# An attention, MLP, attention kernel: the second attention's inputs prepared during the MLP stage, the MLP's first rows loaded before stage one ends

**Profile.** How to read it: one execution, slowest core, us unless ns; L and a number is a source line. 1 busy time by engine, 2 the same in 40 slices (tenths; PEclk the granted TensorE clock), 3 DMA queues, 4 the chain that set the end, 5 groups by cost and what they waited for, 6 DMA issues and landing times. The chain is left out here.

```text
span 1174.7 us, 27388 instructions
## 1 busy us (share of the span) xinstructions
PE 1085.1 (92%) x8976; PEld 918.0 (78%) x8976; DVE 691.9 (59%) x2683; ACT 648.2 (55%) x2204; POOL 321.9 (27%) x507
## 2 busy tenths in 40 slices
PE   4899999999999998499999999999947999999995
PEld 4788888888888886389898989899935877778773
DVE  3567777777777776472222122122126899999994
ACT  3455555555555555273333333333316999999993
POOL 1133333333333333100000000000000355555556
PEclk8899999999999998699999999999978999999998
DMA  7311111221111100361011011012241122211200
GB/s 264 93 39 48 49 48 47 67 60 61 47 47 47 47 28 10 87 210 55 1 55 54 0 54 54 0 54 72 55 116 57 33 76 78 76 50 64 76 22 28
DMA packets 65357, 71.18 MB, mean 61 GB/s; under 512 B 7057, under 2 KB 41105, under 8 KB 65297
## 3 DMA queue, kind: packets, MB, share of 16 engines
q1 hardware_dynamic: 65296, 70.42, 19.0%
HBM read 49.43 MB, written 20.97 MB: 60 GB/s over the span
## 5 line engine op out<-in xcount | busy, mean ns | idle before, releaser
L689 POOL TENSOR_TENSOR pr<-pr,rec 128x512 f32<-128x512 f32 x128 | 130.5, 1040 | 302.2 <-DVE rec L947 302.2
L1466 ACT ACTIVATE pr<-pr,nmax 128x128 f32<-128x128 f32 x512 | 198.2, 397 | 4.0 <-DVE nmax L1559 4.0
L1906 ACT ACTIVATE g_m<-J,b_part_m 128x256 f32<-128x256 f32 x128 | 60.6, 474 | 218.5 <-PE J L162 218.5
L791 ACT ACTIVATE pr<-pr,nmax 128x256 f32<-128x256 f32 x256 | 126.7, 501 | 3.6 <-DVE nmax L936 3.5
L1559 DVE CUSTOM_DVE_ANT_0 pr<-S,madd 128x128 f32<-128x128 f32 x512 | 114.0, 281 | 1.9 <-issue 1.3
L1883 POOL TENSOR_TENSOR resid_m<-resid_m,b_all_m 128x512 f32<-128x512 f32 x16 | 22.9, 1457 | 325.3 <-DMA resid_m<-in_x 325.3
L1466 ACT ACTIVATION_READ_ACCUMULATOR pr<-pr,nmax 128x1 f32 x512 | 100.7, 197 | 0.0
L936 DVE CUSTOM_DVE_ANT_0 pr<-S,madd 128x256 f32<-128x256 f32 x256 | 92.5, 418 | 7.7 <-PE S L1127 7.6
L162 PE MATMUL J<-nT0hi_m,uphi_m 128*128 128x256 f32 x256 | 73.1, 286 | 9.8 <-DVE uplo_m L150 9.0
L162 PE MATMUL J<-hThi,wkhi 128*128 128x256 f32 x256 | 75.8, 296 | 4.7 <-DVE wvlo L150 4.7
L162 PE MATMUL J<-wqhi,hThi 128*128 128x512 f32 x128 | 56.6, 442 | 18.9 <-DVE hTlo L1516 11.0
(11 more groups left out here) (234 smaller groups left out, 3207.3 us busy)
## 6 DMA issues: line engine op xcount, KB each, us to landing
staged<-in_L_xattn_mlp_w SPq DMA_DIRECT2D x16, 512.0 KB, 4.7
rows<-in_ctx SPq DMA_DIRECT2D x16, 256.0 KB, 2.8
rows<-in_x SPq DMA_DIRECT2D x16, 256.0 KB, 3.1
kept_c<-hThi SPq DMA_DIRECT2D x16, 256.0 KB, 2.6
kept_c<-hTlo SPq DMA_DIRECT2D x16, 256.0 KB, 2.8
kept_n<-n_out SPq DMA_DIRECT2D x16, 256.0 KB, 2.4
n_in<-kept_n SPq DMA_DIRECT2D x16, 256.0 KB, 3.8
resid_m<-in_x SPq DMA_DIRECT2D x16, 256.0 KB, 2.9
```

The costliest lines, as they stand in the source:

```text
L689: pool.tensor_tensor(part, part, by.unsqueeze(2).broadcast_to([P, per_bank, keys]), ALU.mult).then_inc(normed, 1)
L791: last = nc.scalar.activation(part, part, ACT.Exp, bias=nmax[slot][:, at], scale=-1.0, accum_out=den[slot][:, at])
L1466: last = nc.scalar.activation(pr[k][:, i, :], pr[k][:, i, :], ACT.Exp, bias=nmax[k][:, i:i + 1], scale=-1.0, accum_out=den[r][:, at:at + 1])
L1906: nc.scalar.activation(g[slot][:, :], J[j][:, 0:PR], ACT.Gelu_apprx_tanh, bias=b1_part[:, f, :]).then_inc(J_taken[j], 1)
```

**Old kernel.**

| | us |
|---|---|
| median of 3 runs (1174.67 to 1183.6) | 1176.48 |
| the profiled execution | 1176.46 |
| its span | 1174.7 |
| PE busy in the span | 1085.1 |
| DVE, ACT, POOL busy | 691.9, 648.2, 321.9 |
| stage one, about | 0 to 488 |
| middle stage, about | 489 to 861 |
| stage three, about | 861 to 1175 |

**Computes.**

```python
# layer 0: latents x (16,128,512) attend to [ctx ; x], 16 heads of 32
q = x @ q_w + q_b;  k, v = split(concat([ctx, x], 1) @ kv_w + kv_b)
p = softmax(where(mask, q @ k.T / 32, -inf))
n = rmsnorm((p @ v) @ out_w + out_b + x) * postnorm_w
y = gelu(n @ mlp_w1 + mlp_b1) @ mlp_w2 + mlp_b2 + x        # width 512 -> 2048 -> 512
# layer 1: y attends to ctx, 32 query heads and 8 key heads of 16
q = y @ Wq + bq;  k = ctx @ Wk + bk;  v = ctx @ Wv + bv
p = softmax(q @ k.T / 4 + mask1)
out = layernorm((p @ v) @ Wo + bo + y) * gamma + beta
```

**Patch.** Part of it are these places. (1) `handover` issues the two loads of `n_in` before entry 14. (2) The middle stage's `up` weights, the second attention's vectors, masks and first context get their memory at the top; `wq`, `wo` and `wc` of stage three are no longer tiles of their own but columns 0:512, 512:1024 and 1024:1280 of `up`. (3) SP issues the vectors, both masks, the context of entry 0 (`load_ahead`) and four units in the middle stage, behind its weights, the fifth unit behind the store loop. (4) ACT and DVE split the five units in the last pair, at the end of the steps 5, 6, 10, 11 and 12, when PE is done with the columns that are overwritten. (5) Stage three has no weight splits, and SP loads only the context of entry 1 ahead of the periods.

```diff
+        up = [top.enter_context(nc.sbuf_tensor(f"up{h}", [P, KC, FF], F32R)) for h in HALVES]
...
+        wq_1, wo_1, wc_1 = ([t[:, :, cols] for t in up]
+                            for cols in (slice(0, H), slice(H, 2 * H), slice(2 * H, 2 * H + 2 * KW1)))
+        u0 = staging.first[2]
+        late = {u0 + 2: [(whole, wc_1)]}
+        for n in range(2):
+            late[u0 + n] = [(whole, [w_[:, 2 * n:2 * n + 2, :] for w_ in wq_1])]
+            late[u0 + 3 + n] = [(whole, [w_[:, 2 * n:2 * n + 2, :] for w_ in wo_1])]
+
+        def load_ahead(sp):
+            for to, frm in zip(ahead[:4], (bq, bo, gamma, beta)):
+                sp.dma_start(to[:, :], frm.partition_broadcast(P)).then_inc(loaded["consts_loaded"], 16)
+            for n, frm in enumerate((bk, bv)):
+                sp.dma_start(ahead[4][:, n * KW1:(n + 1) * KW1], frm.partition_broadcast(P))\
+                    .then_inc(loaded["consts_loaded"], 16)
+            for s in range(2):
+                sp.dma_start(ahead[5 + s][:, :], add_mask[s, 0]).then_inc(loaded[f"mask_loaded{s}"], 16)
+                sp.wait_ge(sems["c_stored"][s], 32 * (B // 2))
+            for h in range(2):
+                sp.dma_start(cT0[h][:, :, :].bitcast(F32), kept_c[0, h]).then_inc(loaded["c_loaded0"], 16)
...
+            do["handover"]()
             entry(do, B - 2, 0, turned=False)
...
+                def handover():
+                    for s in range(2):
+                        sp.wait_ge(sems["n_stored"][s], 16)
+                        sp.dma_start(n_in[:, :, s * R:(s + 1) * R], kept_n[s]).then_inc(sems["n_loaded"], 16)
...
-                    for s in range(2):
-                        sp.wait_ge(sems["n_stored"][s], 16)
-                        sp.dma_start(n_in[:, :, s * R:(s + 1) * R], kept_n[s]).then_inc(sems["n_loaded"], 16)
...
-                load_context(Entry(0))
-                load_mask(Entry(0))
-                for to, frm in [(bq_all[:, :], q_b), (bc_all[:, 0:KW1], k_b), (bc_all[:, KW1:2 * KW1], v_b),
-                                (bo_all[:, :], o_b), (nw_all[:, :], norm_w), (nb_all[:, :], norm_b)]:
-                    sp.dma_start(to, frm.partition_broadcast(P)).then_inc(consts_loaded, 16)
                 load_context(Entry(1))
-                load_mask(Entry(1))
-                for u in range(u0, end):
-                    if u not in staging.prefetched(2):
-                        staging.load(sp, u)
                 all_periods(sp, period)
...
-                    if b.it is None and b.n == -1:
-                        for u in OUT:
-                            staging.take_hi(nc, act, u, targets[u])
-                for u in QUERY + (CONTEXT,):
-                    staging.take_hi(nc, act, u, targets[u])
...
+                pe.wait_ge(staging.split, staging.splits(len(staging.units)))
                 all_periods(pe, period)
...
+        u_late = staging.first[2]
+        LATE = {5: u_late, 6: u_late + 1, 10: u_late + 2, 11: u_late + 3, 12: u_late + 4}
...
+                load_ahead(sp)
+                for u in staging.prefetched(2):
+                    staging.load(sp, u)
...
-                for u in staging.prefetched(2):
+                for u in range(staging.prefetched(2)[-1] + 1, staging.first[3]):
                     staging.load(sp, u)
...
                         nc.scalar.activation(gs[slot][0][:, :], g[slot][:, :], ACT.Copy).then_inc(g_hi, 1)
+                        if not ahead and f in LATE:
+                            staging.take_hi(nc, act, LATE[f], late[LATE[f]])
```

57 lines of the change are left out of this document (22 added, 35 removed).

**Outcome.** Run time went down by 1.2%.

The changed kernel takes 1163.8 us (median of 4 runs, 1157.34 to 1166.08) against 1177.22 us for the kernel before (4 runs); the ratio is 0.9878, interval 0.9844 to 0.9912. The forecast was 1158.9 us, in a range of 1153.5 to 1166.5. The profiled execution took 1163.32 us, where before it was 1176.46.

A forecast was written before the change was run, and what follows sets the result against it. PE, full at full clock in two long stretches, bounds the kernel, so gains lie in the holes between stages. Terms 3.1 + 9.5 + 5.0 = 17.6 us off 1176.5 give 1158.9 us, range 1153.5 to 1166.5.

The forecast's parts named there:

- The handover: First to middle stage: earlier n_in loads bring the first GELU and what follows forward; 3.1 us, bounds 1.35 and 3.8.
- the second hole: Middle to third stage: with constants resident and no splits ahead, PE's query begins sooner; 9.5 us, bounds 8 and 12.
- Rival C: First boundary: bias, residual and weight loads set the pace, or nothing comes; 1160.7 to 1162 us, chance 0.16.
- The early loads and the five splits: Middle stage: added DMAs fit SP's free time, splits fit ACT's and DVE's idle time in the last pair; cost nothing.
- rival D: Last middle-stage pair: last half of Wo lands too late for its split, so slower; 1179 us if 20 late, chance 0.03.
- The collision of POOL's additions and DVE's splits: Start of middle stage: POOL's residual adds fall on the end of DVE's fourth split and on the fifth; no term.
- The ramp: Start of third stage: without the splits of Wo, Qn waits only for PE's second query; 5.0 us, bounds 0 and 5.1.
- not 5 us shorter: Third stage: the forecast is wrong if first query to the end is not 5 us shorter.
- no gap from exp 2 on: Third stage's start: sign that ACT runs without a gap from exp 2 on.
- Rival A: Second boundary, into the third stage: PE's clock stays up, so the query runs faster; 1155.5 us, chance 0.13.

The follow-up runs named there:

- the second set of runs: The changed kernel measured once more with nothing altered, beside the other runs; 1157.56 us, ratio 0.9835.
- both_back: Changed kernel with vectors, masks, first context and the five weight splits back in stage three, only the earlier n_in loads kept; 1172.68 us, ratio 0.9965.
- no_handover: Changed kernel with the two n_in loads again issued behind the last store of stage one; 1158.88 us, ratio 0.9864.

**Why the prediction was right, and where its sum was off.**

The sign, the bottleneck and four of the five steps held; the sum was 4.2 us too large against the profiled execution's span (17.6 against 13.4). By the stretches of the table the three terms came to 0.16 (2.91 - 2.75), 9.16 and 4.32 us, so that 2.9 of the 4.2 are missing in the first. That the second set of runs has its median, 1157.56, within 1.4 us of the forecast is luck: its profile has 4.9 us back in stage one, which no term of the sum is about.

*The handover (3.1 us).* This is the step that failed. It has two halves. "ACT can start at once", the issue at 492.2 and the GELU near 498.5 were right within 0.5 us: the GELU came 2.63 us sooner, and the part missing is the landing, for which 0.5 us was charged and 0.98 was due (4.43 against 3.45; up to 7.35 in other executions). The second half was the sentence that the first GELU "frees the bank on which PE's unbroken run begins", taken to mean that a run begun sooner ends sooner. In its place: PE began it at half clock, behind 2.77 us of idle time instead of 0.82, and lost 2.75 us; only with fillers, where the clock was equal, did the handover arrive. My bounds of 1.35 and 3.8 were bounds of the start, not of the end; the end's lower bound was 0. The range also added 9.5 for the second hole where that term's own bound was 8; with 8 its lower sum would be 1167.1, not 1165.6. Rival C named 1160.7 to 1162 us for "nothing comes", but by a wait that didn't exist.

*The early loads and the five splits (0).* Right: SP has issued the 22 added DMAs by 533.2 us (535 in the forecast) and issues the last unit at 830.64; the steps are 2.81 us, PE is full, and ACT has no wait for staged data among the last pair's five splits. No run gives rival D anything. The collision of POOL's additions and DVE's splits didn't come either: the additions ran from 494.51 for 3.33 us, beside the fourth split and the start of the fifth, which took 1.22 and 1.26 us.

*The second hole (9.5 us).* Measured 9.16, with PE idle 1.67 us where 1.5 was named. The forecast read it as one wait, for the vectors, with ACT's splits in front. The runs show that it had two covers, one behind the other: without the constants' loads but with the splits, 12.96 - 8.35 = 4.6 us are gained; without the splits but with the loads, nothing (13.15); the last 3.7 us come only with both. A term so made can't be divided between its edits.

*The ramp (5.0 us).* Measured 4.32 in the first profile and 7.17 in the second; by the splits alone 49.81 - 46.34 = 3.5. The mechanism is right (the 4.46 us wait for Qn comes back with the splits); its size was read from one execution as if the clock were given, and it moves by 2.9 us between executions of one kernel. Two of the forecast's own signs bear on this. From its first query to its last res addition the third stage is 4.3 us shorter in the first profile and 5.6 in the second, where "not 5 us shorter" was to count against it; and ACT was to have no gap from exp 2 on, but waits 0.96 us ahead of the inverse.

*Rival A (the clock stays up across the second boundary, 1155.5 us).* It didn't happen by itself: after 1.67 us of idle time the query ran at 0.50 in the changed kernel. With the gap filled it did, and gave 1155.07 us. That this is almost A's number is in part luck, as stage one's last store is at 482.51 there: behind it the kernel is 17.4 us shorter than before, where A wanted 21.0. The argument against it, the 0.70 at 880 us after gaps of 0.9 and 1.5, was sound, and should have been used at the first boundary too. The Trainium skill (TensorE: Matmul & The Clock Gate, The HAM clock gate) says that the gate's activity window is free-running and doesn't start with the kernel, so that the cold part varies from run to run. The two profiles of one kernel agree with that: the same ramp took 45.40 and 42.55 us, with the low clock at different places. So a ramp read from one trace of this kernel is uncertain by some 3 us.

*What stays open.* Why both_back lies 5.2 us below the kernel before in the totals when its stretches say 0.4; stage one's last store falls anywhere from 482.5 to 488.3 us in kernels with equal code up to there, and the profiles don't tell whether an edit shifts how often. For the same reason the runs don't settle whether the handover is worth anything in the median. The handover alone in the kernel before was not tried: as that kernel lays out its tiles it can't be made. Why the landing of the fifth unit scatters by 3 us, and whether the earlier issue itself makes it longer, no run settles.

**What to carry to other kernels.**

A gain at the start of a dense stretch counts only if PE does the stretch at the same clock: look at the granted clock in the window behind the new start, and take 0 as the lower bound when a gap of 2 to 3 us is left ahead of it. Here the clock was at 1.00 behind gaps of 0.8 and 0.95 us, at 0.57 for 4 us behind one of 1.85, and at 0.53 for 6.5 us behind one of 2.77. Where such gaps can't be removed, products that nobody reads, sized to the gap and placed where PE waits for nothing new, kept the clock up here; in one ramp they were worth 3.8 us against the first profile of the same kernel and 0.9 against the second. When executions differ by more than an edit is worth, cut each profile at fixed landmarks and compare stretches.

**What the runs showed that I had not expected.**

- The 357 us of the middle stage behind its third up product came out as 356.9 to 357.3 us in six runs and as 358.5 to 359.8 in the other eight, and none lies between. All six had a clock of 1.00 behind the third up product. Five of them took 356.9 to 357.0; in the sixth, no_handover (357.30), ACT waited 2.32 us for the next unit of `up` weights and PE was held for a few tenths.
- In seven profiles with the handover, the residual loads in their place and nothing added ahead of the first up product, the first GELU came 11.0 to 14.0 us behind stage one's last store, and the last addition of the middle stage 371.3 to 371.9 us behind it: 3 us at the start made 0.6 at the end.
- The fifth unit of weights (128 x 1024 words) was taken 3.45 to 7.35 us after its issue, with the handover and the residual loads ahead of it 4.4 to 7.35. With the residual loads later it was 3.5 us in two runs and 5.22 in a third, so their place alone doesn't set it.
